# Combine weights of a mixture-of-experts block spread over partitions by DMA in place of a selection matmul

## The chip, the cores and the metric

One core of one Trainium2 chip. The metric is the device time of one execution in microseconds, less is better; times given are of single executions, or the median of several. The engines are TensorE (PE; its weight loads are listed as PEld), VectorE (DVE), ScalarE (ACT), GpSimd (POOL) and SyncE (SP), whose queue here only issues DMAs.

## The reference

A transformer block on x of shape (8, 512, 128), fp32: layer norm, chunk-masked attention with 16 heads of 8, an output projection, a residual with layer norm, then the routed feed-forward part, and again a residual with layer norm. The part that the change touches:

```python
weights, idx = _gate(xf, gate_w, gate_b)                 # top 2 of 16 experts, from the top 2 of 4 groups
combine = (one_hot(idx, 16) * weights[..., None]).sum(1) # [tokens, 16], two entries a row are not zero
h1 = einsum('td,edi->tei', xf, We1) + be1                # 16 experts, inner width 64
h3 = einsum('td,edi->tei', xf, We3) + be3
h = silu(h1) * h3
yo = einsum('tei,eid->ted', h, We2) + be2
y = einsum('te,ted->td', combine, yo)
z = silu(xf @ ws1 + bs1) * (xf @ ws3 + bs3) @ ws2 + bs2  # shared part, inner width 128
out = x + layernorm(y + z)
```

All 16 experts are computed for all tokens, and the combine weight of a token and an expert scales that expert's hidden values before the down projection.

## The kernel before

The kernel has two stages. The first (to about 443 us) is the attention of all 8 batches, with the norms, the router's logits and the softmax and top-k of the router between its instructions. The second, the expert stage, runs over the 8 batches of 512 tokens and within each over 9 units: unit 0 is the shared part (inner width 128), units 1 to 8 are pairs of experts (2 x 64). A unit's tiles are 128 inner columns on the partitions by 512 tokens. fp32 products are made of three fp32r matmuls (high x high, low x high, high x low; `three_pass`, L396 to L399).

One unit p of batch b, with the lines of the kernel before:

- PE, `unit` (L597): three matmuls into `ps_h1`, three into `ps_h3`; for p >= 1 a seventh, L615, that multiplies a constant 0/1 matrix `sel` with the transposed combine weights `cT` (32 rows: the high and the low parts of 16 experts) and so puts the two experts' weights on their 64 partitions each, in a PSUM bank `ps_c`. Then `down` (L624) of the unit two back: three matmuls into `ps_y`, and at unit 1 two more, L631 and L632, for the experts' output biases.
- ACT: `silu_tile` (L830) reads `ps_h1`; `hidden_hi` (L837) rounds the finished hidden tile of the unit before to fp32r.
- DVE, `hidden` (L1156): for p >= 1 L1167, (ps_h3 + bias) * silu into `gated`, then L1170, times `ps_c`, into `hbuf`; unit 0 has L1164 only.
- POOL, `hidden_lower` (L1367): the low part of the hidden tile.

Once a batch: DVE copies the next batch's weights and their low part into `comb` (L1057, L1059), PE transposes them (L648), ACT copies them to `cT` (L847); the batch before is evacuated (L841), transposed (L641), normed and stored. `cT` and the transposed activations `xfT_hi`, `xfT_lo` have two buffers each, `silu`, `gated` and `hbuf` three. PE runs ahead of the others by at most two units through the PSUM banks.

The order on each engine is written out by hand, and semaphores carry every dependence. SP's queue is one list in order: `place_group` in the attention stage (it copies keys and queries between partitions; L324, L326, and four pairs of L333 and L336, L333 reading 8 partitions of `qk_split` twice each into 16), `save_xf` (activations to DRAM), then for each batch `store_out` and `load_xf` for a later batch. The constants come in one transfer (L303), of which `sel` is 512 KB of 658 KB, and ACT rounds `sel` to fp32r once (L765).

Of the kernel before, what the change touches and what calls it, by code (L numbers as in the profile page):

```python
# [38 lines left out]
P = 128  # L39
# [60 lines left out]

IDENT, MASK, SEL, TRI, REV = 0, P, 2 * P, 2 * P + (NP - 1) * P, 2 * P + (NP - 1) * P + EG * EG
ONES = REV + E
# [19 lines left out]
def shape_constants():  # L122

    c = np.zeros((P, NCONST), np.float32)
    c[:, IDENT:IDENT + P] = np.eye(P)
    q, k = np.arange(P)[:, None], np.arange(P)[None, :]
    allowed = (k // CHUNK > q // CHUNK) | ((k // CHUNK == q // CHUNK) & (k <= q))
    c[:, MASK:MASK + P] = np.where(allowed, 0.0, MASKED)
    for p in range(NP - 1):
        for col in range(P):  # L130
            for half in range(2):
                c[half * E + 2 * p + col // INTER, SEL + p * P + col] = 1.0
    c[:, TRI:TRI + EG * EG] = (np.arange(EG)[None, :] < np.arange(EG)[:, None]).astype(np.float32).reshape(1, -1)
    c[:, REV:REV + E] = E - np.arange(E)
    for j in range(HG):
        c[ROWS + j, ONES + j] = c[ROWS + HG + j, ONES + j] = 1.0
    return c


def block_kernel(nc, x, w_attn, cols, w13, w2, b13, gate_w, rows, be2, const, out):  # L140
    ctx = ExitStack()
    with ctx:
# [10 lines left out]
        mask_bf = sb("mask_bf", [P, P], BF16)  # L153
        sel = sb("sel", [2 * E, (NP - 1) * P], F32R)
        wa = sb("wa", [P, 4, C])
# [8 lines left out]
        be = sb("be", [2 * E, C])  # L164
        be_hi = sb("be_hi", [2 * E, C], F32R)
        be_lo = sb("be_lo", [2 * E, C], F32R)
        w13_hi = sb("w13_hi", [P, 2, NP, P], F32R)
# [48 lines left out]
        h_lo = [kmf[:, 3 + i, :] for i in range(3)]  # L216
        cT = [kmf[0:2 * E, 6 + i, :] for i in range(2)]
        comb = sb("comb", [P, NT, 2 * E])
        comb_all = sb("comb_all", [P, B * NT, E])
# [12 lines left out]
        ps_h3 = [ps_a[1][:, 512 * i:512 * i + 512] for i in range(2)]  # L232
        ps_c = ps_b

# [7 lines left out]
        weights_hi, weights_lo = sem("weights_hi"), sem("weights_lo")  # L242
        operands_cleared, ones_placed, half_set = sem("operands_cleared"), sem("ones_placed"), sem("half_set")
        scores_ready, maxes_done = sem("scores_ready"), sem("maxes_done")
# [20 lines left out]
        xf_saved, combine_ready, comb_hi, km_zeroed = sem("xf_saved"), sem("combine_ready"), sem("comb_hi"), sem("km_zeroed")  # L265
        xf_in = [sem("xf_in0"), sem("xf_in1")]
        wait_carrier = [sem("wait_carrier_dve"), sem("wait_carrier_pool")]
        out_ready, stored = sem("out_ready"), sem("stored")
# [27 lines left out]
        def _(sp):  # L296
# [71 lines left out]
            save_xf(B - 2, use_number(LAST, "xfT"))  # L368
            load_xf(2, 0)
            save_xf(LAST, use_number(B, "xfT"))  # L370
            sp.wait_ge(xf_saved, 32 * B + 1)

            with sp.Fori(0, B // 2 - 2) as i:
                store_out(i * 2)
                load_xf(i * 2 + 3, 1)
                store_out(i * 2 + 1)
                load_xf(i * 2 + 4, 0)
            store_out(B - 4)
            load_xf(B - 1, 1)
            for b in range(B - 3, B):  # L380
                store_out(b)
            sp.wait_ge(stored, 16 * B + 1)
# [3 lines left out]
        def _(pe):  # L386
# [210 lines left out]
            def unit(b, p, par, down_prev):  # L597

                q = b * NP + p
                odd = (par + p) % 2  # L600
                if p == 0:
                    pe.wait_ge(xf_in[odd], 32 * (b // 2) + 32 if isinstance(b, int) else (b - odd) * 16 + 32)
                xs_hi, xs_lo = xfT_hi[odd][:, :], xfT_lo[odd][:, :]
                early = isinstance(q, int) and q < 2
                if not early:
                    pe.wait_ge(silu_done, q - 1)
                three_pass(ps_h1[par], w13_hi[:, 0, p, :], w13_lo[:, 0, p, :], xs_hi, xs_lo
                           ).then_inc(h1_ready, 1)
                if not early:
                    pe.wait_ge(h_done, q - 1)  # L610
                last = three_pass(ps_h3[par], w13_hi[:, 1, p, :], w13_lo[:, 1, p, :], xs_hi, xs_lo)
                if p >= 1:
                    if p == 1:
                        pe.wait_ge(cT_ready, b + 1)
                    last = nc.tensor.matmul(ps_c[par][:, :], sel[:, P * (p - 1):P * p], cT[b_parity(b, par, p)],  # L615
                                            start=True, stop=True)
                last.then_inc(h3_ready, 1)
                if down_prev:
                    down(b if p >= 2 else b - 1, (p - 2) % NP, par)
# [4 lines left out]
            def down(b, p, par):  # L624
                q = b * NP + p
                if p == 0 and not (isinstance(b, int) and b == 0):
                    pe.wait_ge(y_evacuated, b)
                pe.wait_ge(h_split, q + 1)
                if p == 1:
                    c = cT[b_parity(b, par, p)]  # L630
                    nc.tensor.matmul(ps_y[:, :], be_hi[:, :], c, start=False, stop=False)  # L631
                    nc.tensor.matmul(ps_y[:, :], be_lo[:, :], c, start=False, stop=False)  # L632
                last = three_pass(ps_y[:, :], w2_hi[:, p, :], w2_lo[:, p, :], h_hi[p % 3], h_lo[p % 3],
                                  start=p == 0, stop=p == NP - 1)
                last.then_inc(down_done, 1)
# [8 lines left out]
            def c_transposes(b):  # L644

                pe.wait_ge(combine_ready, b + 1)
                for t in range(NT):
                    last = nc.tensor.transpose(ps_m[0:2 * E, P * t:P * t + P], comb[:, t, :], ident)  # L648
                last.then_inc(cT_in_psum, 1)
# [59 lines left out]
        def _(act):  # L709
# [49 lines left out]
            def split_experts(part):  # L759

                if part == 0:
                    act.wait_ge(w_in, 32)
                    for dst, src in ((gw_hi, gw[:, :]), (be_hi[:, :], be[:, :])):
                        nc.scalar.activation(dst, src, ACT.Identity).then_inc(weights_hi, 1)
                    nc.scalar.activation(sel[:, :], cst[0:2 * E, SEL:TRI], ACT.Identity).then_inc(weights_hi, 1)  # L765
                dst, _, src = third(part)
                nc.scalar.activation(dst, src, ACT.Identity).then_inc(weights_hi, 1)
# [75 lines left out]
            def evacuate_c(b, parity):  # L843
                if not (isinstance(b, int) and b < 2):
                    act.wait_ge(down_done, (b - 1) * NP)
                act.wait_ge(cT_in_psum, b + 1)
                nc.scalar.activation(cT[parity], ps_m[0:2 * E, :], ACT.Identity).then_inc(cT_ready, 1)  # L847

# [37 lines left out]
        def _(dve):  # L886
# [77 lines left out]
            def split_experts(part):  # L964

                dve.wait_ge(weights_hi, 4 + part)
                if part == 0:
                    for dst, src, hi in ((gw_lo, gw[:, :], gw_hi), (be_lo[:, :], be[:, :], be_hi[:, :])):
                        nc.vector.tensor_tensor(dst, src, hi.bitcast(F32), ALU.subtract
                                                ).then_inc(weights_lo, 1)  # L970
# [81 lines left out]
            def combine(b):  # L1052
# [3 lines left out]
                c = comb_all[:, batch_of(b, NT), :]  # L1056
                nc.vector.tensor_copy(comb[:, :, 0:E].bitcast(F32R), c).then_inc(comb_hi, 1)  # L1057
                dve.wait_ge(comb_hi, b + 1)
                nc.vector.tensor_tensor(comb[:, :, E:2 * E].bitcast(F32R), c, comb[:, :, 0:E], ALU.subtract  # L1059
# [96 lines left out]
            def hidden(b, p, par):  # L1156

                q = b * NP + p
                dve.wait_ge(silu_done, q + 1)
                dve.wait_ge(h3_ready, q + 1)  # L1160
                if not (isinstance(q, int) and q < 3):
                    dve.wait_ge(h_split, q - 2)
                if p == 0:
                    nc.vector.scalar_tensor_tensor(hbuf[0], ps_h3[par], b13c[:, 1, 0:1], silu[0], ALU.add, ALU.mult  # L1164
                                                   ).then_inc(h_done, 1)
                    return
                nc.vector.scalar_tensor_tensor(gated[p % 3], ps_h3[par], b13c[:, 1, p:p + 1], silu[p % 3],  # L1167
                                               ALU.add, ALU.mult).then_inc(gated_done, 1)
                dve.wait_ge(gated_done, b * (NP - 1) + p)
                nc.vector.tensor_tensor(hbuf[p % 3], ps_c[par][:, :], gated[p % 3], ALU.mult).then_inc(h_done, 1)  # L1170

# [65 lines left out]
        def _(pool):  # L1237
# [110 lines left out]
            pool.wait_ge(ones_placed, 2)  # L1348
            inverse_deviation(0, 1)
            for g in range(2, G):  # L1350
                clear_operand(g)
# [77 lines left out]
```

## Time and profile before

| | us |
|---|---|
| runs, device time | 668.64, 670.86, 672.06 |
| median | 670.86 |
| span of the profiled execution, first to last instruction | 667.2 |

The profiled execution's device time is not listed apart from its span; the median lies 3.7 us above the span. The expert stage is about 224 us of the span, from 443 us on.

A page's and a view's rows are read so: L12 is line 12 of the kernel; a group of instructions has its output and inputs by the program's names, shapes as partitions x elements, the count, then busy us and mean ns of one, then the idle time of that engine just before them and what ended most of it. Slices are fortieths of the span, in tenths of busy time. DMA packets are the pieces in which the 16 DMA engines move data; those under 512 B in the stretches shown are the small packets that end a transfer on an engine, or rows of small inputs. Matmuls overlap in the pipeline, so the distance of their starts tells their cost, not their listed length.

### The profile page before, as it was taken

How to read it: one execution, taken by the hardware profiler on the slowest of the kernel's cores; microseconds unless marked ns; L12 is line 12 of the kernel's file. 1: busy time of each engine (PE TensorE's matmuls, PEld its weight loads, DVE VectorE, ACT ScalarE, POOL GpSimd, SP SyncE). 2: the span in 40 equal slices, each digit the busy share in tenths (PEclk: the TensorE clock that was granted, in tenths of full speed). 3: DMA queues.
4: the chain of work that ended last, by engine and by line, in shares of the span. 5: the costliest groups of instructions: out<-in, count | busy, mean ns of one | idle time of the engine just before them, and what ended most of it. 6: DMA issues, size and time to landing. Idle time of an engine off the chain costs nothing.

```text
span 667.2 us, 12435 instructions
## 1 busy us (share of the span) xinstructions
PE 617.0 (92%) x3688; PEld 383.9 (58%) x3688; DVE 472.8 (71%) x949; ACT 361.6 (54%) x641; POOL 306.2 (46%) x446
## 2 busy tenths in 40 slices
PE   3588999999999999999999998689999799999993
PEld 3354555656655655565656655356776466666662
DVE  3776767877867867877867878945778855665664
ACT  2056766756656656656656656434455344444441
POOL 5624343633633643643642633524554344554553
PEclk9999999999989989999999999689999999999998
DMA  8311211221121121221121140000110101101001
GB/s 271 86 33 25 48 25 38 36 57 38 32 56 37 34 55 33 38 55 36 34 55 38 33 119 1 0 32 0 33 59 21 48 1 47 49 0 47 16 0 32
DMA packets 20718, 28.35 MB, mean 42 GB/s; under 512 B 4273, under 2 KB 9041, under 8 KB 20561
## 3 DMA queue, kind: packets, MB, share of 16 engines
q1 hardware_dynamic: 20688, 28.00, 17.3%
q8 instruction: 14, 0.23, 0.1%
q14 instruction: 16, 0.12, 0.1%
HBM read 9.11 MB, written 6.29 MB: 23 GB/s over the span
## 4 chain that ended last, share of the span: by engine, by line
PE 71%; DVE 12%; POOL 6%; issue 5%; ACT 4%; DMA 1%; SPq 0%; POOLq 0%; ACTq 0%; DVEq 0%
PE ps_b L470 12%; PE ps_o L486 11%; PE ps_a L437 10%; PE ps_a L397 4%; PE ps_a L399 4%; PE ps_a L398 4%; PE ps_a L440 4%; DVE negmax L933 4%; PE ps_o L397 4%; PE ps_b L615 3%; PE ps_m L496 2%; DVE after L900 2%; PE ps_o L399 2%; PE ps_o L398 2%; POOL rstd L1250 2%
## 5 line engine op out<-in xcount | busy, mean ns | idle before, releaser
L747 ACT ACTIVATE pt<-ps_b 128x512 f32<-128x512 f32 (+1 forms) x352 | 191.7, 558 | 127.9 <-PE ps_b L470 124.1
L933 DVE TENSOR_REDUCE negmax<-ps_a 128x2 f32<-128x1024 f32 (+2 forms) x192 | 196.8, 1040 | 43.6 <-PE ps_a L440 41.5
L470 PE MATMUL ps_b<-qd,km 104*128 104x256 f32 (+3 forms) x512 | 168.3, 388 | 5.5 <-ACT pt L747 4.3
L1367 POOL TENSOR_TENSOR km<-pt,km 128x512 fp32r<-128x512 f32 x72 | 93.2, 1294 | 110.9 <-ACT km L837 109.9
L470 PEld LDWEIGHTS ps_b<-qd,km 104*128 104x128 f32 x512 | 85.1, 195 | 74.7 <-ACT pt L747 37.4
L437 PE MATMUL ps_a<-km,qd 96*128 96x512 f32 (+1 forms) x352 | 115.1, 402 | 9.8 <-DMA km<-qk_split 6.6
L1273 POOL TENSOR_SCALAR_AFFINE_SELECT pt<-pt 64x512 f32<-64x512 f32 x128 | 88.9, 694 | 75.9 <-ACT pt L747 56.1
L486 PE MATMUL ps_o<-pt,vaug 128*32 128x512 f32 (+3 forms) x1024 | 99.1, 462 | 2.3 <-POOL pt L1278 2.3
L830 ACT ACTIVATE pt<-ps_a,b13c 128x512 f32<-128x512 f32 x72 | 49.5, 689 | 81.4 <-PE ps_a L399 80.6
L1167 DVE SCALAR_TENSOR_TENSOR pt<-ps_a,b13c,pt 128x512 f32<-128x512 f32 x64 | 48.0, 750 | 53.3 <-PE ps_b L615 45.1
L437 PEld LDWEIGHTS ps_a<-km,qd 96*128 96x128 f32 x352 | 63.4, 199 | 14.9 <-issue 6.7
L440 PE MATMUL ps_a<-mask_bf,ident_bf 128*128 128x128 bf16 (+2 forms) x352 | 63.8, 257 | 0.0
L397 PE MATMUL ps_a<-xfT_hi,w_hi 128*128 128x512 f32 x144 | 60.1, 417 | 2.2 <-DVE pt L1170 2.2
L1289 POOL TENSOR_SCALAR shift<-negmax 128x16 fp32r<-128x16 f32 x32 | 7.2, 224 | 114.1 <-DVE negmax L933 114.1
L399 PE MATMUL ps_a<-xfT_hi,w_lo 128*128 128x512 f32 x144 | 58.2, 404 | 0.0
L398 PE MATMUL ps_a<-xfT_lo,w_hi 128*128 128x512 f32 x144 | 57.8, 401 | 0.0
L837 ACT ACTIVATE km<-pt 128x512 fp32r<-128x512 f32 x72 | 44.7, 621 | 12.4 <-DVE pt L1170 11.7
L440 PEld LDWEIGHTS ps_a<-mask_bf,ident_bf 128*128 128x128 bf16 x352 | 22.2, 101 | 47.1 <-issue 47.1
L1170 DVE TENSOR_TENSOR pt<-ps_b,pt 128x512 f32<-128x512 f32 x64 | 44.2, 691 | 2.2
L397 PE MATMUL ps_o<-km,w_hi 128*128 128x512 f32 x72 | 35.2, 489 | 4.5 <-POOL km L1367 4.5
L486 PEld LDWEIGHTS ps_o<-pt,vaug 128*32 128x32 f32 x1024 | 20.9, 109 | 31.2 <-issue 25.0
L1278 POOL MEMSET pt<- 64x512 f32 x64 | 33.2, 519 | 10.2 <-POOL pt L1273 10.2
(148 smaller groups left out, 868.2 us busy)
## 6 DMA issues: line engine op xcount, KB each, us to landing
qd<-qk_split SPq DMA_DIRECT2D x32, 128.0 KB
km<-qk_split SPq DMA_DIRECT2D x128, 32.0 KB
qd<-qk_split SPq DMA_DIRECT2D x32, 64.0 KB
km<-qk_split SPq DMA_DIRECT2D x128, 16.0 KB
xfT_kept<-xfs_hi SPq DMA_DIRECT2D x8, 256.0 KB, 2.1
xfT_kept<-xfs_lo SPq DMA_DIRECT2D x8, 256.0 KB, 2.2
xfT_hi<-xfT_kept SPq DMA_DIRECT2D x8, 256.0 KB, 3.1
xfT_lo<-xfT_kept SPq DMA_DIRECT2D x8, 256.0 KB, 3.4
```

The source lines that it names most:

```text
L397: nc.tensor.matmul(dst, lhs_hi, rhs_hi, start=start, stop=False)
L398: nc.tensor.matmul(dst, lhs_hi, rhs_lo, start=False, stop=False)
L399: return nc.tensor.matmul(dst, lhs_lo, rhs_hi, start=False, stop=stop)
L437: nc.tensor.matmul(bank[:, :, 0:width], qd[0:ROWS, g, P * t:P * t + P], km[0:ROWS, g, js[0]:js[-1] + 1, P * t:T], start=True, stop=False)
L440: last = nc.tensor.matmul(bank[:, :, 0:P], ident_bf[:, :], mask_bf[:, :].unsqueeze(1).broadcast_to([P, len(js), P]), start=False, stop=True)
L470: last = nc.tensor.matmul(bank[:, i * width:i * width + width], km[0:ROWS_SHIFTED, g, j, P * k:P * k + P], qd[0:ROWS_SHIFTED, g, 0:width], ...
L486: last = nc.tensor.matmul(ps_o[32 * j:32 * j + VW, 0:width], vaug[:, k, HG * g + j, :], pt[:, k, j, T - width:T], start=k == NT - 1, stop= ...
L747: nc.scalar.activation(pt[:, k, heads[0]:heads[0] + len(heads), T - width:T], src, ACT.Exp).then_inc(exps_done, 1)
L830: nc.scalar.activation(silu[p % 3], ps_h1[par], ACT.Silu, bias=b13c[:, 0, p:p + 1]).then_inc(silu_done, 1)
L933: nc.vector.tensor_reduce(negmax[:, g % 2, t, heads[0]:heads[0] + len(heads)], src, AX.X, ALU.max, negate=True).then_inc(maxes_done, 1)
L1273: nc.gpsimd.affine_select(out=v, in_=v, compare_op=ALU.is_ge, fill=0.0, base=0, pattern=[[0, 2], [0, HG], [1, CHUNK]], channel_multiplier= ...
L1367: nc.gpsimd.tensor_tensor(h_lo[p % 3], hbuf[p % 3], h_hi[p % 3].bitcast(F32), ALU.subtract).then_inc(h_split, 1)
```

## The change

The combine weights are no longer put on their 64 partitions by a matmul. They are kept a second time as plain fp32, transposed with the rest (`comb` now has 128 columns, in 32 to 47 the fp32 copy, the rest zero), and copied by ScalarE to `cf`, 16 partitions (32 to 47) by 512 tokens. From there SP issues for each unit 1 to 8 of each batch one DMA that reads the pair's two rows 64 times each into `cb[p - 1]`, 128 x 512 fp32 in SBUF. There is one such buffer for each of the 8 units, and `cf` has two. VectorE first multiplies `cb` into `silu` (from SBUF), then adds the bias to `ps_h3` and multiplies. The two bias matmuls and `cT` are padded to 128 rows; `sel`, its constants and its rounding go. SP's list per batch is now: the load of the next batch's activations, the next batch's first seven tiles, the store of the batch before, the eighth tile.

```diff
@@ SP
-            load_xf(2, 0)
+            def spread_c(b, parity, first, after_last):
+                for p in range(first, after_last):
+                    if isinstance(b, int) and b == 0:
+                        sp.wait_ge(c_kept, 1)
+                    elif p == 1 or p > 3:
+                        sp.wait_ge(h_done, (b - 1) * NP + (max(p, 3) + 1))
+                    pair = cf[parity][2 * (p - 1):2 * p, :]
+                    sp.dma_start(cb[p - 1], pair.unsqueeze(1).broadcast_to([2, INTER, T])).then_inc(cb_in[p - 1], 16)
+            def batch_transfers(b, parity):
+                if not (isinstance(b, int) and (b == 0 or b == LAST)):
+                    load_xf(b + 1, 1 - parity)
+                if not (isinstance(b, int) and b == LAST):
+                    spread_c(b + 1, 1 - parity, 1, 8)
+                if not (isinstance(b, int) and b == 0):
+                    store_out(b - 1)
+                if not (isinstance(b, int) and b == LAST):
+                    spread_c(b + 1, 1 - parity, 8, NP)
+            spread_c(0, 0, 1, NP)
+            for b in range(2):
+                batch_transfers(b, b % 2)
             save_xf(LAST, use_number(B, "xfT"))
             sp.wait_ge(xf_saved, 32 * B + 1)
             with sp.Fori(0, B // 2 - 2) as i:
-                store_out(i * 2)
-                load_xf(i * 2 + 3, 1)
-                store_out(i * 2 + 1)
-                load_xf(i * 2 + 4, 0)
+                batch_transfers(i * 2 + 2, 0)
+                batch_transfers(i * 2 + 3, 1)
+            for b in range(B - 2, B):
+                batch_transfers(b, b % 2)
+            store_out(LAST)
@@ PE, unit
-                last = three_pass(ps_h3[par], w13_hi[:, 1, p, :], w13_lo[:, 1, p, :], xs_hi, xs_lo)
-                if p >= 1:
-                    if p == 1:
-                        pe.wait_ge(cT_ready, b + 1)
-                    last = nc.tensor.matmul(ps_c[par][:, :], sel[:, P * (p - 1):P * p], cT[b_parity(b, par, p)],
-                                            start=True, stop=True)
-                last.then_inc(h3_ready, 1)
+                three_pass(ps_h3[par], w13_hi[:, 1, p, :], w13_lo[:, 1, p, :], xs_hi, xs_lo).then_inc(h3_ready, 1)
@@ ACT, evacuate_c
-                nc.scalar.activation(cT[parity], ps_m[0:2 * E, :], ACT.Identity).then_inc(cT_ready, 1)
+                nc.scalar.activation(cf[parity], ps_m[2 * E:3 * E, :], ACT.Identity).then_inc(c_kept, 1)
+                nc.scalar.activation(cT[parity], ps_m[:, :], ACT.Identity).then_inc(cT_ready, 1)
@@ DVE, combine and hidden
+                nc.vector.tensor_copy(comb[:, :, 2 * E:3 * E], c).then_inc(combine_ready, 1)
...
+                gate = silu[p % 3]
+                if p >= 1:
+                    dve.wait_ge(cb_in[p - 1], b * 16 + 16)
+                    gate = gated[p % 3]
+                    nc.vector.tensor_tensor(gate, cb[p - 1], silu[p % 3], ALU.mult).then_inc(gated_done, 1)
+                    dve.wait_ge(gated_done, b * (NP - 1) + p)
                 dve.wait_ge(h3_ready, q + 1)
...
-                nc.vector.scalar_tensor_tensor(gated[p % 3], ps_h3[par], b13c[:, 1, p:p + 1], silu[p % 3],
-                                               ALU.add, ALU.mult).then_inc(gated_done, 1)
-                dve.wait_ge(gated_done, b * (NP - 1) + p)
-                nc.vector.tensor_tensor(hbuf[p % 3], ps_c[par][:, :], gated[p % 3], ALU.mult).then_inc(h_done, 1)
+                nc.vector.scalar_tensor_tensor(hbuf[p % 3], ps_h3[par], b13c[:, 1, p:p + 1], gate, ALU.add, ALU.mult
+                                               ).then_inc(h_done, 1)
@@ POOL, start
+            for padded in (be_hi[:, :], be_lo[:, :], comb[:, :, :].rearrange("p t e -> p (t e)")):
+                nc.gpsimd.memset(padded.bitcast(F32), 0.0).then_inc(padding_cleared, 1)
+            pool.wait_ge(padding_cleared, 3)
```

## Rows read from the trace of the kernel before

**Rows 1.** The page: the span, and busy us (share) x instructions by engine.
```profile
span 667.2 us, 12435 instructions
PE 617.0 (92%) x3688; PEld 383.9 (58%) x3688; DVE 472.8 (71%) x949; ACT 361.6 (54%) x641; POOL 306.2 (46%) x446
```

**Rows 2.** Timeline of SP's queue: start us, us, what, out<-in, count.
```profile
552.83 0.41 SPq L357 DMA_DIRECT2D out<-pt  x1
...
577.99 0.41 SPq L357 DMA_DIRECT2D out<-pt  x1
```

**Rows 3.** Windows of two batches: busy us of each engine, granted clock, DMA share, GB/s.
```profile
core 0: us, PE busy (x) PEld busy (x) DVE busy (x) ACT busy (x) POOL busy (x), PEclk, DMA share, GB/s
552.83:577.99 25.16, 25.16 (x100) 17.04 (x100) 15.56 (x32) 12.13 (x21) 12.88 (x11) 1.00 0.11 32
577.99:603.00 25.01, 25.01 (x99) 16.91 (x99) 15.56 (x32) 11.98 (x20) 12.87 (x11) 1.00 0.11 31
```

**Rows 4.** Timeline of units 0, 1 and the start of 2 of one batch.
```profile
553.93 0.40 PE L397 MATMUL ps_a<-xfT_hi,w_hi 128*128 128x512 f32 x1
...
556.02 0.40 PE L397 MATMUL ps_a<-xfT_hi,w_hi 128*128 128x512 f32 x1
...
557.52 0.18 PEld L615 LDWEIGHTS ps_b<-km,sel 32*128 32x128 f32 x1 [0.36 <-issue]
...
557.94 0.19 PEld L397 LDWEIGHTS ps_o<-km,w_hi 128*128 128x128 f32 x1 [0.24 <-issue]
...
558.74 0.40 PE L397 MATMUL ps_a<-xfT_hi,w_hi 128*128 128x512 f32 x1
```

**Rows 5.** Groups by line.
```profile
L615 PE MATMUL ps_b<-km,sel 32*128 32x512 f32 x64 | 31.4, 491 | 0.0
...
L1170 DVE TENSOR_TENSOR pt<-ps_b,pt 128x512 f32<-128x512 f32 x64 | 44.2, 691 | 2.2
...
L1137 DVE TENSOR_TENSOR wa_lo<-wa,wa_hi 128x512 fp32r<-128x512 f32 x1 | 0.7, 692 | 1.7 <-ACT wa_hi L808 1.7
...
L1057 DVE CAST comb<-comb_all 128x64 fp32r<-128x64 f32 (+1 forms) x8 | 2.9, 359 | 0.0
```

**Rows 6.** The chain that ended last, to 60 us: start us, us, what.
```profile
4.36 4.10 DMA b13c<-in_b
...
42.98 0.95 ACT sel L765
```

**Rows 7.** DMA view of 553.5 to 560 us: a store and two loads.
```profile
DMA packets 816, 0.79 MB, mean 121 GB/s; under 512 B 48, under 2 KB 560, under 8 KB 816
...
q1 hardware_dynamic: 816, 0.79, 42.1%
...
xfT_hi<-xfT_kept SPq DMA_DIRECT2D x1, 256.0 KB, 3.1
```

**Rows 8.** DMA view of 435.5 to 438 us: two saves of 128 rows, fortieths.
```profile
GB/s 131 197 393 492 328 360 393 426 360 360 393 426 295 393 459 393 295 393 459 393 328 393 230 99 0 0 0 0 0 0 0 0 0 0 0 0 0 0 0 0
DMA packets 288, 0.52 MB, mean 210 GB/s; under 512 B 32, under 2 KB 32, under 8 KB 288
```

**Rows 9.** Timeline: a key broadcast's issue, and the first transposed weights' copy.
```profile
316.81 0.71 SPq L333 DMA_DIRECT2D km<-qk_split  x1
...
442.67 0.59 ACT L847 ACTIVATE km<-ps_m 32x512 fp32r<-32x512 f32 x1 [1.27 <-PE ps_m L648]
```

**Rows 10.** DMA view of 318.15 to 318.83 us: that key broadcast's packets.
```profile
DMA packets 24, 0.03 MB, mean 48 GB/s; under 512 B 8, under 2 KB 8, under 8 KB 24
...
q1 hardware_dynamic: 24, 0.03, 34.3%
```

**Rows 11.** Timeline: matmuls at half the clock, and the last gating operation.
```profile
434.81 0.63 PE L398 MATMUL ps_a<-xfT_lo,w_hi 128*128 128x512 f32 x1
...
435.23 0.63 PE L399 MATMUL ps_a<-xfT_hi,w_lo 128*128 128x512 f32 x1
...
653.53 0.75 DVE L1167 SCALAR_TENSOR_TENSOR pt<-ps_a,b13c,pt 128x512 f32<-128x512 f32 x1 [0.64 <-ACT pt L830]
```

## What I expect of the change, and why

> **What bounds the kernel now.** I read the page's busy times and slices first, then the windows of single batches, then the timeline inside one batch. TensorE is busy 92% of the span, VectorE 71% [rows 1]. In the expert stage, from about 443 us to the end, the SP queue issues one output store per batch, 25.16 us apart [rows 2], and in such a batch TensorE is busy for all 25.16 us, VectorE 15.56, ScalarE 12.13, GpSimd 12.88, the DMA engines 11% [rows 3]. So this stage is TensorE's, and everything else has room. Inside it a unit without a selection matmul (unit 0) goes from one first up-projection matmul to the next in 556.02 - 553.93 = 2.09 us, one with it takes 558.74 - 556.02 = 2.72 us [rows 4]. The one extra matmul of 512 columns costs 0.63 us: it and the weight load behind it each start after an idle stretch of the weight loader, 0.36 and 0.24 us [rows 4], which the other nine matmuls don't have.
>
> **Removed.** 64 selection matmuls (8 pairs, 8 batches) [rows 5]: 64 x 0.63 = 40.3 us, all on TensorE and so on the path. VectorE keeps two operations a unit: the product that read the PSUM bank of the selection (691 ns) becomes one from SBUF, at the 692 ns of the one SBUF product of that shape [rows 5]; that is nothing, and VectorE has 9 us a batch to spare. The ScalarE copy of the selection matrix (0.95 us, on the chain) and 512 KB of the constants' load go; that load ends shortly before the batch of small loads on which GpSimd waits 4.1 us on the chain [rows 6]. 512 KB at some 390 GB/s [rows 8] would be 1.3 us. Together I take 2 us off the head, between 0 and 2.5, because three memsets are added to GpSimd there.
>
> **Added and cheap.** One VectorE copy of 64 columns (0.36 us) and one ScalarE copy of the transposed weights (0.59 us) a batch, 8 of each [rows 5, 9]: hidden in engines that are about half idle. Padding the transposes and the two bias matmuls to 128 rows changes no column count: nothing. A GpSimd memset of comb and two small ones: in the head, counted above.
>
> **Added and dear: the transfers.** Each unit's 128 x 512 fp32 tile, 256 KB in 128 packets of 2 KB, is now filled by a DMA that reads two adjacent rows of SBUF, each 64 times. There are 64 of these. Two things in the trace price them.
> How many DMA engines take part: each engine posts one small packet at the end of its part. Three 128-row transfers post 48 small packets, 16 each [rows 7]; the broadcast of the keys (8 source rows onto 16 rows) posts 8 [rows 10]. So 8 source rows use 8 engines; 2 source rows should use 2. One engine moves 2 KB in about 84 ns (16 engines at 387 GB/s, the mean of the full slices [rows 8]). With two engines, a transfer takes at least 64 x 84 ns = 5.4 us.
> What the source side gives: the key broadcast moves its 16 packets of 2 KB in 0.68 us at 48 GB/s, and its packets took 34.3% x 16 x 0.68 / 16 = 0.233 us each [rows 10], not 0.084. Eight engines reading eight adjacent rows deliver what two engines deliver alone. So four adjacent rows give one engine's rate, and a pair that lies inside four such rows gives one engine's rate too, not two: 24 GB/s, or 10.9 us for 256 KB. That has the start of a short transfer in it; less one packet of 84 ns it is 0.60 us and 27.5 GB/s, or 9.5 us. I take the middle, 10.2 us a transfer. The lower end for the whole question is 5.4 us (no sharing), and below that stands the two engines' own rate; proportional sharing (two of eight rows, 12 GB/s, 21 us) is the upper end, and speaks against itself because one engine reads one row at a time and gets 24 GB/s in the store [rows 8].
> The Trainium skill says the same of both: "DMA: Bandwidth & Descriptors", section "Why a DMA increments its semaphore by 16 and not by 1", lets the slowest dimension of the access pattern set the engine count, and its "Rules for kernel authors" warn of a leading dimension under 16. "SBUF — State Buffer", section "Door 1: The DMA port swizzle", puts four adjacent partitions behind one port of 27.2 GB/s; the pairs start at partition 32, two to a port. By that figure a transfer is estimated at 9.6 us and the whole about 38 us shorter than mine. The count of small packets and the 48 GB/s agree with both pages; that two rows alone share one port no row here shows.
>
> Eight transfers a batch are then 82 us on the two engines, where TensorE would need 25.16 - 8 x 0.63 = 20.1 us. The transfers set the pace. The turning point is 2.5 us a transfer. All transfers go down one queue in order, and it never runs dry: with 8 tiles the next batch's transfers are released as units are consumed (units 1 to 3 after unit 3, the others after their own), so some five or more wait at any time. The queue also carries the batch's two loads and one store: 42.1% x 6.5 us = 2.7 us of each engine [rows 7]; seven such batches make 19 us. SP's order is moved as well: the load for the next batch, then seven tiles, the store, the eighth tile. A load so stands behind about eight tiles and lands just before its batch; the wait of TensorE at unit 0 costs nothing, since the tile for unit 1 is 10 us behind. In one place the queue does run dry: SP waits for the last batch's saved activations to land after batch 1's list, with everything ahead of it in the queue, and only then issues again. That costs one issue-to-land latency of 1.35 us (issue at 316.81, packets from 318.15 [rows 9, 10]) and one save, 3.5 us in all.
>
> **The sum**, against the profiled execution: the scaled weights of batch 0 stand in SBUF at 442.67 + 0.59 = 443.3 [rows 9], 2 earlier by the head, first packet 1.35 later: 442.6. Then 64 x 10.2 = 655. Other traffic 19, the dry place 3.5. After the last tile: the product 0.7, and what follows the last gating operation in the kernel before, 667.2 - 653.5 = 13.7 [rows 1, 11], with 1 us for a slower TensorE clock: 15.5. Span 442.6 + 655 + 19 + 3.5 + 15.5 = 1136. The span is 667.2 and the median of the three runs 670.86, so 3.7 us lie outside it or between executions: **1140 us**.
> TensorE's clock doesn't matter to this: at 1.2 GHz a matmul follows the last in 435.23 - 434.81 = 0.42 us [rows 11], so a unit's nine are 3.8 us inside a 10.2 us step.
>
> **Rivals.**
> Two engines at their own rate (chance 0.09): either the source side doesn't share between two rows, or the two engines drift two tiles apart and so read from different groups of rows. 442.6 + 64 x 5.4 + 38 = 826, so 830 us. For it: the trace has no two-row transfer. Against: the 48 GB/s.
> The other side, transfers hidden (0.04): the pieces are spread so that a tile takes under 2.5 us, by more engines and a source that gives more than two engines' rate. TensorE bounds again: 670.9 - 40.3 - 2 = 629 us. For it: 256 KB with 128 source rows lands in 3.1 us [rows 7]. Against: both counts above; more engines alone don't help if the source rows give 24 GB/s. That the builder turns the broadcast into something else than 64 reads of a row, so that the change isn't what it says, ends here too.
> Reads of one row by turns (0.03): proportional sharing, 21 us a tile, some 1850 us.
> Transfers limited by the shared source rows (0.84): my forecast. Its own range: 9.5 us a tile gives 1095, 10.9 gives 1185; a partial drift of the two engines takes it lower. I give 1060 to 1200, which leaves the three rivals and a little of this case out, 2 in 10.
>
> Faster by over 0.5% (3.4 us, about what a measurement can tell from no change): 0.04. Within it: 0.01, since it would need a tile price just at the turning point. Slower: 0.95.
>
> **What would show it.** Issues of the tiles: time to land far over 10 us as they queue. Waits: VectorE's product waiting for the DMA of that tile some 7 us a unit; TensorE's busy share of the stage near a quarter to a half and its clock at 1.2 GHz for stretches. DMA: a share near 2/16 and about 25 GB/s through the stage, 8 tiles adding 16 small packets a batch. Packets of 2 KB at about 160 ns; 84 ns would mean the first rival. A small-packet count of 16 a tile would mean that the engine count was misread. The first 440 us should be as before but for about 2 us. The prediction is wrong if the stage's batches take near 20 us, or if a tile's cost is not 10 us.

## The result, and the profile after

The changed kernel takes 1087.36 us (median; 1076.70 to 1091.31, 4 runs), the kernel before 671.46 (668.64 to 673.73, 4 runs): 1.617 times as long, 95% interval 1.606 to 1.627. The prediction was 1140, from 1060 to 1200.

The page of the changed kernel: span, busy times, then two rows of slices, the chain's shares, and the group that waits most.

```profile
span 1084.6 us, 12478 instructions
PE 700.0 (65%) x3624; PEld 432.5 (40%) x3624; DVE 478.2 (44%) x957; ACT 366.7 (34%) x648; POOL 304.5 (28%) x449
...
PEclk9999999999999998755666675655665665765755
DMA  6211212121212220111111112111112112112111
...
DMA 42%; PE 29%; SPq 12%; DVE 8%; issue 5%; POOL 2%; ACT 2%; ACTq 0%; POOLq 0%; DVEq 0%
...
L1179 DVE TENSOR_TENSOR pt<-km,pt 128x512 f32<-128x512 f32 x64 | 44.4, 694 | 449.0 <-DMA km<-pt 449.0
```

The span grew by 417 us, and VectorE's new product (L1179) waits 449 us for the tiles' DMA: 64 waits of 7 us. TensorE falls from 92% [rows 1] to 65%, with more idle time in the last 24 of 40 slices, where the granted clock is 0.5 to 0.8 as well. The DMA engines look nearly idle at a tenth, but that share is spread over sixteen: in this stage two of them are busy all the time.

The window of one batch in the middle, and the DMA view of 500 to 501.6 us, in batch 0's tiles.

```profile
758.50:839.00 80.50, 35.08 (x91) 22.55 (x91) 16.40 (x34) 12.96 (x21) 12.66 (x11) 0.61 0.16 39
```

```profile
DMA packets 21, 0.04 MB, mean 26 GB/s; under 512 B 1, under 2 KB 1, under 8 KB 21
## 3 DMA queue, kind: packets, MB, share of 16 engines
q1 hardware_dynamic: 21, 0.04, 12.4%
```

This batch is 80.5 us where it was 25.16 [rows 3] (the next one is 75.0, and the mean is 77.5). A share of 12.4% is two engines of sixteen; 12.4% x 16 x 1.6 us over 20 data packets is 159 ns each, against 84 for a packet whose engine is not held up [rows 8]. Two engines together move one 2 KB packet per 80 ns, 25.6 GB/s.

VectorE's product marks when a tile has landed. The timeline near the start, late, and at the end:

```profile
459.66 0.69 DVE L1179 TENSOR_TENSOR pt<-km,pt 128x512 f32<-128x512 f32 x1 [8.11 <-DMA km<-pt]
...
470.06 0.69 DVE L1179 TENSOR_TENSOR pt<-km,pt 128x512 f32<-128x512 f32 x1 [8.07 <-DMA km<-pt]
...
942.47 0.69 DVE L1179 TENSOR_TENSOR pt<-km,pt 128x512 f32<-128x512 f32 x1 [6.03 <-DMA km<-pt]
952.55 0.69 DVE L1179 TENSOR_TENSOR pt<-km,pt 128x512 f32<-128x512 f32 x1 [8.60 <-DMA km<-pt]
960.45 0.69 DVE L1179 TENSOR_TENSOR pt<-km,pt 128x512 f32<-128x512 f32 x1 [6.42 <-DMA km<-pt]
...
1069.72 0.69 DVE L1179 TENSOR_TENSOR pt<-km,pt 128x512 f32<-128x512 f32 x1 [6.05 <-DMA km<-pt]
```

The first tiles are 10.4 us apart; late ones are 10.1 and 7.9 us apart in turn. The mean over all tiles is (1069.72 - 459.66) / 63 = 9.68 us, all other traffic included. That is less than 128 packets of 80 ns, 10.24 us, and is the first thing to explain. The second is the head: the first score maxima stand at 28.83 us in the changed kernel's timeline and at 24.79 in the one of before, though nothing was added in front of them but three short memsets.

### The profile page after: what moved, and what is told of

Read it like the earlier page. It is cut to its first block, busy times and chain, and to the rows that moved or that the text cites. A ratio compares the mean times of both kernels' runs of the same rounds, so it can differ in the third digit from the quotient of the medians.

```text
span 1084.6 us, 12478 instructions
## 1 busy us (share of the span) xinstructions
PE 700.0 (65%) x3624; PEld 432.5 (40%) x3624; DVE 478.2 (44%) x957; ACT 366.7 (34%) x648; POOL 304.5 (28%) x449
## 4 chain that ended last, share of the span: by engine, by line
DMA 42%; PE 29%; SPq 12%; DVE 8%; issue 5%; POOL 2%; ACT 2%; ACTq 0%; POOLq 0%; DVEq 0%
DMA km<-pt 40%; PE ps_b L488 7%; PE ps_o L504 7%; PE ps_a L455 6%; SPq L376 5%; DVE negmax L947 3%; PE ps_a L458 2%; SPq L355 2%; SPq L350 2%; PE ps_m L514 1%; DVE after L914 1%; DMA xfT_kept<-xfs_lo 1%; POOL rstd L1265 1%; PE ps_m L422 1%; PE ps_b L471 1%
## 5 line engine op out<-in xcount | busy, mean ns | idle before, releaser
L415 PE MATMUL ps_a<-xfT_hi,w_hi 128*128 128x512 f32 x144 | 89.7, 623 | 262.2 <-DVE pt L1184 170.4
L1179 DVE TENSOR_TENSOR pt<-km,pt 128x512 f32<-128x512 f32 x64 | 44.4, 694 | 449.0 <-DMA km<-pt 449.0
L415 PEld LDWEIGHTS ps_a<-xfT_hi,w_hi 128*128 128x128 f32 x144 | 39.8, 276 | 296.6 <-DVE pt L1184 195.1
L416 PE MATMUL ps_a<-xfT_lo,w_hi 128*128 128x512 f32 x144 | 78.6, 546 | 0.0
L417 PE MATMUL ps_a<-xfT_hi,w_lo 128*128 128x512 f32 x144 | 77.4, 537 | 0.0
L415 PE MATMUL ps_o<-km,w_hi 128*128 128x512 f32 x72 | 47.3, 657 | 35.5 <-POOL km L1385 35.4
L1184 DVE SCALAR_TENSOR_TENSOR pt<-ps_a,b13c,pt 128x512 f32<-128x512 f32 x72 | 54.1, 751 | 27.2 <-PE ps_a L417 20.7
L415 PEld LDWEIGHTS ps_o<-km,w_hi 128*128 128x128 f32 x72 | 19.0, 265 | 67.9 <-POOL km L1385 62.7
L417 PEld LDWEIGHTS ps_a<-xfT_hi,w_lo 128*128 128x128 f32 x144 | 40.8, 283 | 11.5
L416 PEld LDWEIGHTS ps_a<-xfT_lo,w_hi 128*128 128x128 f32 x144 | 41.6, 289 | 6.0
```

The costliest lines, as they stand in the source:

```text
L415: nc.tensor.matmul(dst, lhs_hi, rhs_hi, start=start, stop=False)
L416: nc.tensor.matmul(dst, lhs_hi, rhs_lo, start=False, stop=False)
L417: return nc.tensor.matmul(dst, lhs_lo, rhs_hi, start=False, stop=stop)
```

## The experiments

The diffs show the lines that carry each experiment, with "..." where lines lie between them; semaphore counts, tile widths and evacuations that follow from them are left out. Experiments 1 to 7 were executed once each, 8 and 9 four times (medians are given).

**1. The pair's rows 64 partitions apart.**

```diff
-cf = [ptf[2 * E:3 * E, 12 + i, :] for i in range(2)]
+cf = [ptf[:, 12 + i, :] for i in range(2)]
...
-nc.vector.tensor_copy(comb[:, :, 2 * E:3 * E], c)
+nc.vector.tensor_copy(comb[:, :, 32:32 + E // 2], halves[:, :, :, 0])
+nc.vector.tensor_copy(comb[:, :, 96:96 + E // 2], halves[:, :, :, 1])
...
-pair = cf[parity][2 * (p - 1):2 * p, :]
+pair = cf[parity][32 + p - 1:96 + p:64, :]
```

> The changed kernel with one thing altered: the two source rows of a pair lie 64 partitions apart (rows 32 to 39 and 96 to 103 instead of neighbours within 32 to 47); still 2 DMA engines, 128 packets of 2 KB a tile, the same results. Theory (source rows that lie behind one outlet of SBUF share one engine's rate): each engine now reads at its own rate, packets take 84 ns instead of 160, a tile 64 x 84 ns = 5.4 us, and the time falls from 1087 us to 449 + 64 x 5.4 + 19 + 3.5 + 15 = 832 us. Rival A (reading one row over and over costs 160 ns a packet wherever the row lies): nothing changes, 1075 to 1095 us. Rival B (only rows that are direct neighbours disturb each other) also gives 832 here and is told apart by the next run.

Measured: 819.73 us. Its DMA view of 600 to 601.6 us:

```profile
DMA packets 39, 0.08 MB, mean 50 GB/s; under 512 B 0, under 2 KB 0, under 8 KB 39
## 3 DMA queue, kind: packets, MB, share of 16 engines
q1 hardware_dynamic: 39, 0.08, 13.1%
```

The same two engines with the same packets move twice as much, 13.1% x 16 x 1.6 / 39 = 86 ns a packet, and most tiles are 5.3 us apart (5.57 in the mean). Reading a row over and over isn't what costs; where the two rows lie is.

**2. The rows 32 partitions apart.** As experiment 1, with 64 and 96 in place of 32 and 96.

> The same with the pair's rows 32 partitions apart (rows 64 to 71 and 96 to 103). The Trainium skill's page SBUF - State Buffer, section Door 1: The DMA port swizzle, puts partitions that differ by 32 behind the same port. Theory with that map: as the changed kernel, packets near 160 ns, about 1087 us (1060 to 1110). Rival B (only neighbours disturb each other): 84 ns and 832 us.

Measured: 1121.42 us. So it isn't neighbourhood: rows 32 apart (64 to 71 and 96 to 103) disturb each other as neighbours do, rows 64 apart (32 to 39 and 96 to 103) don't. This is the map of the Trainium skill, "SBUF — State Buffer", section "Door 1: The DMA port swizzle", and the trace agrees at 25.6 GB/s a port where the page gives 27.2. The time came 11 us over the range given: tiles are 10.26 us apart in the mean here, 9.68 in the changed kernel. The layout has four consecutive tiles behind one port, the changed kernel's two.

**3. Four source rows behind one port, four engines.** Each expert's row is kept twice; a tile's DMA reads four neighbouring rows 32 times each.

```diff
-nc.vector.tensor_copy(comb[:, :, 2 * E:3 * E], c)
+nc.vector.tensor_copy(comb[:, :, 2 * E:4 * E].rearrange("p t (e r) -> p t e r", r=2), c.unsqueeze(3).broadcast_to([P, NT, E, 2]))
...
-pair = cf[parity][2 * (p - 1):2 * p, :]
-sp.dma_start(cb[p - 1], pair.unsqueeze(1).broadcast_to([2, INTER, T]))
+four = cf[parity][4 * (p - 1):4 * p, :]
+sp.dma_start(cb[p - 1], four.unsqueeze(1).broadcast_to([4, INTER // 2, T]))
```

> The changed kernel with each expert's row kept twice, so that a tile's DMA has 4 source rows (4 neighbouring partitions, each read 32 times) and runs on 4 engines. Theory (the source side is the limit): packets take about 4 x 80 = 320 ns, a tile stays near 10 us and the time near 1087 us (1060 to 1130). Rival C (the number of engines is the limit): 4 engines at 160 ns a packet make 5.1 us a tile and some 815 us, at 84 ns 2.7 us and some 660 us.

Measured: 819.68 us, at the number of the rival. The theory as I had put it fell. But the tiles don't come evenly, as four engines at a fixed rate would bring them; VectorE's products in its timeline:

```profile
458.70 0.69 DVE L1180 TENSOR_TENSOR pt<-km,pt 128x512 f32<-128x512 f32 x1 [8.54 <-DMA km<-pt]
468.41 0.69 DVE L1180 TENSOR_TENSOR pt<-km,pt 128x512 f32<-128x512 f32 x1 [7.37 <-DMA km<-pt]
476.87 0.69 DVE L1180 TENSOR_TENSOR pt<-km,pt 128x512 f32<-128x512 f32 x1 [6.98 <-DMA km<-pt]
482.96 0.69 DVE L1180 TENSOR_TENSOR pt<-km,pt 128x512 f32<-128x512 f32 x1 [4.12 <-DMA km<-pt]
487.51 0.69 DVE L1180 TENSOR_TENSOR pt<-km,pt 128x512 f32<-128x512 f32 x1 [2.58 <-DMA km<-pt]
```

9.7, 8.5, 6.1, 4.6 us: the first tile goes at a single port's rate, the next ones faster. Later steps lie between 1.9 and 9.5 us, apart from one of 14.4 where the queue ran dry, and the mean is 5.46. New theory: a DMA's parts on different engines are not held together. Each engine goes on to its part of the next tile as soon as it is done, so with several tiles queued the engines get out of step, stand in different tiles, and read behind different ports. A tile here has a port for itself, so a small lead is enough.

**4 and 5. One tile at a time.** To hold the engines together, SP waits for each tile to land before it issues the next: once with the four rows of experiment 3, once with the changed kernel's pair. SP's loop over the batches is written out in both, in the same order.

```diff
 sp.dma_start(cb[p - 1], ...).then_inc(cb_in[p - 1], 16)
+sp.wait_ge(cb_in[p - 1], b * 16 + 16)
```

> Each expert's row kept twice, 4 source rows and 4 DMA engines a tile, and SP waits for each tile to land before it issues the next, so no two tiles are under way together. Theory (one outlet of 4 neighbouring rows gives one 2 KB packet per 80 ns, whatever the number of engines; without the wait the engines run apart over tiles of different rows, which hides it): packets near 320 ns, 128 x 80 ns = 10.2 us a tile plus about 2 us of latency, tiles 12 to 12.5 us apart, in all about 449 + 64 x 12.3 + 15 = 1250 us (1220 to 1300). Rival (four engines really are twice as fast as two): tiles 4.7 to 7.2 us apart, 770 to 930 us.

> The changed kernel (2 neighbouring rows, 2 engines a tile) with the same wait for each tile. Theory: the two engines can't run apart, all packets of the tiles at 160 ns, 10.2 + 2 us a tile, tiles as far apart as with four rows and four engines (12 to 12.5 us), about 1250 us. The changed kernel's own 9.7 us a tile is explained by the engines running apart; if tiles come out at 11.7 us or less (9.7 + 2), that explanation is wrong.

Measured: 1249.61 us with four engines, 1232.90 with two. Products in the timeline of the one with four, then of the one with two:

```profile
458.55 0.69 DVE L1178 TENSOR_TENSOR pt<-km,pt 128x512 f32<-128x512 f32 x1 [8.52 <-DMA km<-pt]
470.62 0.69 DVE L1178 TENSOR_TENSOR pt<-km,pt 128x512 f32<-128x512 f32 x1 [9.73 <-DMA km<-pt]
482.88 0.69 DVE L1178 TENSOR_TENSOR pt<-km,pt 128x512 f32<-128x512 f32 x1 [10.78 <-DMA km<-pt]
```

```profile
460.34 0.69 DVE L1177 TENSOR_TENSOR pt<-km,pt 128x512 f32<-128x512 f32 x1 [8.11 <-DMA km<-pt]
472.16 0.69 DVE L1177 TENSOR_TENSOR pt<-km,pt 128x512 f32<-128x512 f32 x1 [9.48 <-DMA km<-pt]
483.91 0.69 DVE L1177 TENSOR_TENSOR pt<-km,pt 128x512 f32<-128x512 f32 x1 [10.28 <-DMA km<-pt]
```

They are 12.1 to 12.3 and 11.8 us apart, nearly the same for four engines and for two, and evenly to the end (12.0 to 12.6 and 11.7 to 12.5, up to 13 where a load or a store passes, 16 at one place). The shorter steps are gone, and with them all of experiment 3's gain: four engines of one tile get no more from one port than two. The DMA view of 602 to 603.28 us with four engines says it too:

```profile
DMA packets 16, 0.03 MB, mean 26 GB/s; under 512 B 0, under 2 KB 0, under 8 KB 16
## 3 DMA queue, kind: packets, MB, share of 16 engines
q1 hardware_dynamic: 16, 0.03, 23.2%
```

26 GB/s, four engines busy, 23.2% x 16 x 1.28 / 16 = 297 ns a packet. The 11.8 us lie below the 12 to 12.5 that I had written, and only just above the 11.7 that was to speak against the theory. But that bound took 2 us for the wait, and the trace has a better number. DMA view of 482 to 486 us of the kernel with two engines, GB/s by fortieths of 0.1 us:

```profile
GB/s 41 41 20 20 20 41 20 20 20 41 20 20 20 41 0 0 0 0 0 0 0 0 0 0 0 0 0 0 0 20 20 41 20 20 20 41 20 20 20 41
```

Between two tiles the port stands still for 1.5 us. 11.8 less 1.5 leave 10.3 us of port time a tile, 128 packets of 80 ns, where a tile took 9.68 us with all other traffic in it when the tiles were queued. So the bound would rightly have been 9.7 + 1.5 = 11.2 us, and the theory passes it clearly.

In the changed kernel itself the steps can be seen. DMA view of 941 to 971 us, GB/s by fortieths of 0.75 us:

```profile
GB/s 49 49 27 27 27 25 25 27 25 22 25 27 25 25 27 27 22 27 27 25 25 25 46 49 52 46 27 27 22 27 22 27 27 22 27 22 27 27 22 27
```

The rate is 22 to 27 GB/s, and once every two tiles about 50 for some 3 us. My reading: the leading engine has passed on to a pair behind the next port, the other has not (the view doesn't tell the engines apart). It repeats each second tile because two tiles share a port. Of the 9,984 packets of 2 KB in the trace from 448 to 1069.8 us 3,456 took under 130 ns; 1,792 packets are loads and saves of activations, so at least 1,664 tile packets went at the single rate, and 1,664 x (160 - 84) ns over two engines is 63 us. The same count bears the reading out in the other kernels: 2,336 in experiment 2, where four tiles share a port, and 1,900, almost only the activations, in experiment 5, where no two tiles are under way together.

**6. The tiles filled once.** All batches use batch 0's tiles; the 56 later transfers are left out.

```diff
 def batch_transfers(b, parity):
-    if not (isinstance(b, int) and b == LAST):
-        spread_c(b + 1, 1 - parity, 1, 8)
...
-    if not (isinstance(b, int) and b == LAST):
-        spread_c(b + 1, 1 - parity, 8, NP)
...
-dve.wait_ge(cb_in[p - 1], b * 16 + 16)
+dve.wait_ge(cb_in[p - 1], 16)
```

> The changed kernel with the tiles filled for batch 0 only; all later batches use batch 0's combine weights, so the output of batches 1 to 7 is another. It shows the change without its transfers. Theory: TensorE bounds the expert stage again at 25.16 - 8 x 0.63 = 20.1 us a batch; 667.2 + 4.4 (the head is 4.4 us later in the changed kernel's trace) - 40.3 + 8 (batch 0 still waits for its tiles at 10 us each, less what it hides) gives a wide 630 to 700, and the batches from 3 on are 20.1 us apart. Rival D (the added VectorE wait and product, not the transfers, hold the stage): batches stay above 25 us.

Measured: 718.95 us, above the range; batch 0's own tiles hold it until 527 us, and the later batches are not 20.1 us long. Windows from one store's issue to the next, two steady batches:

```profile
612.98:635.76 22.78, 21.13 (x93) 15.98 (x92) 17.11 (x34) 13.05 (x21) 13.54 (x12) 1.00 0.12 35
635.76:658.55 22.79, 21.13 (x93) 15.96 (x92) 17.33 (x34) 12.97 (x21) 13.51 (x12) 1.00 0.11 35
```

So the transfers hold the stage at 80 us a batch, but without them only 2.3 us a batch are won, not 5. TensorE is no longer always busy. VectorE's busy time grew from 15.56 [rows 3] to 17.3 us, of which one copy more explains some 0.2, and GpSimd's by 0.6 with the same work. The product from SBUF takes 0.89 us in the mean, up to 1.82. What TensorE waits for is GpSimd's low part of the hidden tile, twice in each of these batches; its timeline:

```profile
614.61 0.50 PE L411 MATMUL ps_o<-km,w_hi 128*128 128x512 f32 x1 [0.62 <-POOL km L1381]
...
632.29 0.50 PE L411 MATMUL ps_o<-km,w_hi 128*128 128x512 f32 x1 [0.99 <-POOL km L1381]
```

**7. The product from SBUF alone.** The kernel of experiment 9 below, with VectorE's second product reading a constant SBUF tile instead of the PSUM bank (its output is another).

```diff
-nc.vector.tensor_tensor(hbuf[p % 3], ps_c[par][:, :], gated[p % 3], ALU.mult)
+nc.vector.tensor_tensor(hbuf[p % 3], xall[:, 0:NT, :].rearrange("p t c -> p (t c)"), gated[p % 3], ALU.mult)
```

> The kernel with the padded selection matmul, but VectorE's second product reads an SBUF tile (x of batch 0) in place of the PSUM bank, so its output is another; the same matmuls, waits and operation counts. Theory (a VectorE product with both inputs in SBUF and GpSimd's subtraction hold each other up): single products take up to 1.8 us as in the two kernels with the tiles in SBUF, mean 0.85 to 0.9 us instead of 0.69, and batches are 0.5 to 2 us longer than 22.1, in all 655 to 668 us. Rival (the 22.8 us batches there come from the order of the operations, product before bias): product at 0.69 us and 653 us.

Measured: 661.72 us beside 653.35 of the kernel it is made from. The groups of the two products, experiment 9's first, then this one's:

```profile
L1171 DVE TENSOR_TENSOR pt<-ps_b,pt 128x512 f32<-128x512 f32 x64 | 44.3, 691 | 2.2
```

```profile
L1171 DVE TENSOR_TENSOR pt<-xall,pt 128x512 f32<-128x512 f32 x64 | 72.3, 1130 | 2.2
```

One operand moved from PSUM to SBUF turns 691 ns into 1130 in the mean, more than I had written, and a batch goes from 22.1 to 23.1 us. The rival, the order of the operations, is out: the order is that of the kernel before. The timeline of this run shows what holds the product up:

```profile
562.38 1.28 POOL L1372 TENSOR_TENSOR km<-pt,km 128x512 fp32r<-128x512 f32 x1 [1.31 <-ACT km L838]
...
562.86 1.35 DVE L1171 TENSOR_TENSOR pt<-xall,pt 128x512 f32<-128x512 f32 x1
```

GpSimd's subtraction ends at 563.66, the product at 564.21, 0.55 us later. So it goes throughout the run: of the 48 products that began while such a subtraction ran, 46 end 0.54 to 0.56 us behind its end, however long it still had to go; of the other 16 all but one take 0.69 us. In experiment 9's kernel, with one operand in PSUM, 51 products began beside a subtraction and all took 0.69 us. In the changed kernel the product has both inputs in SBUF and takes 694 ns, but there 63 of 64 run with nothing of GpSimd's beside them; the 64th takes 0.81. The one row of such a product that I had priced it by [rows 5] stood in the head, with GpSimd between two operations.

**8. Through DRAM, and the head.** The 16 rows of a batch are written to DRAM (32 KB), and each tile is filled by two DMAs, one for each expert, from a row of DRAM onto 64 partitions. SP's loop is written out.

```diff
+sp.wait_ge(c_kept, b + 1)
+sp.dma_start(cf_kept[batch_of(b, 1), :, :].rearrange("a e t -> (a e) t"), cf[parity]).then_inc(c_in_dram, 16)
+sp.wait_ge(c_in_dram, b * 16 + 16)
...
-pair = cf[parity][2 * (p - 1):2 * p, :]
-sp.dma_start(cb[p - 1], pair.unsqueeze(1).broadcast_to([2, INTER, T])).then_inc(cb_in[p - 1], 16)
+for half in range(2):
+    e = 2 * (p - 1) + half
+    one = cf_kept[batch_of(b, 1), e:e + 1, :].rearrange("a e t -> (a e) t")
+    sp.dma_start(cb[p - 1][INTER * half:INTER * (half + 1), :], one.broadcast_to([INTER, T])).then_inc(cb_in[p - 1], 16)
```

> The changed kernel with the 16 fp32 rows first written to DRAM (32 KB a batch) and each tile filled by two DMAs, one an expert, from one row of DRAM to 64 partitions, 16 engines each. Theory: neither the source rows nor the engine count limit, a tile takes 1 to 1.5 us of the queue, the transfers are hidden and the time is that of the kernel with its tiles filled once without its slow first batch: 22.8 us a batch, 672 + 4.4 - 8 x (25.1 - 22.8) = 658 us (645 to 680). Rival (reading one row 64 times is slow from DRAM too): above 750 us.

Measured: 663.54 us, 0.985 of the kernel before (0.980 to 0.990): with the rows read from DRAM by sixteen engines the idea of the change wins a little. The source and the number of engines changed together here; experiment 1 shows that rows behind two ports with two engines are not enough. A half tile lands in 2.9 us, the transfers stay ahead of VectorE (it waits 1.4 us for them in all), and batches are 22.9 us, as with the tiles filled once.

The head was tried on this kernel. In the changed kernel's timeline GpSimd's first clearing and VectorE's first normalisation lie side by side:

```profile
6.96 1.80 POOL L1351 MEMSET km<- 128x2048 f32 x1
...
7.31 5.38 DVE L914 TENSOR_SCALAR xn<-xall,mv,rstd 128x128 f32<-128x128 f32 x4
...
10.81 1.80 POOL L1351 MEMSET km<- 128x2048 f32 x1
```

The normalisation ends at 12.69 us, just behind the third of GpSimd's operations in a row (12.61). The trace of the kernel before held a hint of it, farther on, where the next normalisation runs beside the same three operations of GpSimd (19.33 to 24.99 us):

```profile
19.31 5.76 DVE L900 TENSOR_SCALAR xn<-xall,mv,rstd 128x128 f32<-128x128 f32 x4 [2.21 <-POOL rstd L1250]
```

In the kernel before, the clearing began at 8.57 us, after the small loads [rows 6], when the normalisation (7.54 us, 1.11 long) was nearly through. One wait more for GpSimd:

```diff
+pool.wait_ge(xn_ready, 1)
 clear_operand(0)
 clear_operand(1)
```

> The kernel that goes through DRAM, with one wait more: GpSimd begins to clear the key operand only when VectorE has normalised batch 0. Theory: in the changed kernel the constants land 1.6 us earlier, GpSimd's memset of 1.8 us then starts beside VectorE's first normalisation, which takes 5.4 us instead of 1.1, and everything behind is 4.1 to 4.4 us later; with the wait the first score maxima start at 24.8 us again or a little before (28.8 without), and the time falls from 663.5 to about 659.5 us (655 to 662). Rival (the later head comes from something else, the padding memsets or the load order): the maxima stay at 28.8 us and the time at 663.

Measured: 659.01 us, 0.983 (0.977 to 0.990). Times alone can't tell it from the kernel without the wait; its timeline can:

```profile
7.30 1.11 DVE L922 TENSOR_SCALAR xn<-xall,mv,rstd 128x128 f32<-128x128 f32 x4
8.57 1.80 POOL L1359 MEMSET km<- 128x2048 f32 x1 [1.84 <-DVE xn L922]
...
24.56 3.52 DVE L955 TENSOR_REDUCE negmax<-ps_a 128x2 f32<-128x1024 f32 x3 [2.40 <-PE ps_a L466]
```

The normalisation takes 1.11 us again, and the first maxima come at 24.56 us, with the padding memsets still there. They stood at 28.72 without the wait. The 4.2 us of the timeline agree with the 4.5 between the two medians.

**9. The selection matmul kept and padded to 128 rows.** The kernel before, with zero rows added to `sel`, `cT`, `comb` and the bias weights.

```diff
-sel = sb("sel", [2 * E, (NP - 1) * P], F32R)
+sel = sb("sel", [P, (NP - 1) * P], F32R)
...
-cT = [kmf[0:2 * E, 6 + i, :] for i in range(2)]
+cT = [kmf[:, 6 + i, :] for i in range(2)]
-comb = sb("comb", [P, NT, 2 * E])
+comb = sb("comb", [P, NT, P])
```

> The kernel before, with the selection matmul kept and only padded from 32 rows to 128 (sel, cT, comb and the bias matmuls' weights with zero rows). Theory: of the 0.63 us that a selection matmul costs, 0.23 is its 512 columns and 0.40 the idle weight loader around a matmul of another height; padded it costs 0.23, batches go from 25.1 to 21.9 us, in all 671.5 - 64 x 0.40 = 646 us (640 to 655). Rival (the 0.40 us belong to the wait and the bank, not to the height): no change, 668 to 674 us.

Measured: 653.35 us, 0.970 of the kernel before (0.966 to 0.975), the fastest here. Its timeline around a selection matmul:

```profile
574.37 0.40 PE L397 MATMUL ps_a<-xfT_hi,w_hi 128*128 128x512 f32 x1
...
575.54 0.19 PEld L615 LDWEIGHTS ps_b<-km,sel 128*128 128x128 f32 x1
...
575.87 0.19 PEld L397 LDWEIGHTS ps_o<-km,w_hi 128*128 128x128 f32 x1
...
576.70 0.40 PE L397 MATMUL ps_a<-xfT_hi,w_hi 128*128 128x512 f32 x1
```

Neither weight load has an idle stretch before it now; in the kernel before they had 0.36 and 0.24 us [rows 4]. The unit takes 576.70 - 574.37 = 2.33 us where it took 2.72, so the selection matmul costs 0.24 instead of 0.63. A batch takes 22.12 us instead of 25.16. 7 us of what I expected are missing: batches are 0.2 us longer than reckoned, the first three, with the rest of the attention and the router in them, win less, and this execution's attention stage is 2.75 us behind at the save of activations that stands at 389.64 us in the kernel before, for which no run shows a reason.

## Why the prediction was right

Direction, mechanism and size held: two engines a tile, one port, 82 us a batch (77.5 in the mean), TensorE waiting, its granted clock 0.61 in the batch shown, the time of the stage set by the tiles. Against the sum's span of 1136 us the measured 1084.6 is 51 lower: the stage 57 lower, the first packet 6 later. Step by step:

**The price of a tile, 10.2 us: right for a tile alone.** The port gives a packet per 80 ns. Eight rows that delivered 48 GB/s [rows 10] had been read as 85 ns or, less the start, as 74; that the middle hit was in part luck. It is luck too that 9.5 or 9.6 us a tile, the low readings, would have come nearer to 1087: the tiles averaged 9.68 by the drift, not by a faster port. The reason given, four neighbouring rows at one engine's rate, was half of the rule: experiment 2 shows that 32 apart shares as well.

**64 tiles one after the other, 655 us: the step that was mis-sized.** From the first packet (449.0) to the last product (1069.7) are 621 us, where the sum had 655 + 19 + 3.5 = 678. (64 x 10.2 is 653; the 655 is 64 x 10.24, 128 packets of 80 ns.) The packets at single rate account for some 63. I had named it, "a partial drift of the two engines takes it lower", and given it no price; experiments 3, 4 and 5 show that the engines run apart, and the counts of packets what it is worth.

**Other traffic 19 us, the dry place 3.5 us: near.** The dry place stretched one interval of tiles from some 9.6 to 15.2 us, so 5.6. What is left for the traffic is 621 + 63 - 655 - 6 = 23 us.

**The head, 2 us won: wrong, 4.4 lost.** The first tile was issued at 447.7 us, the sum had 441.3. I took the constants' load off the chain and didn't ask what the engine that waited for it would then run beside: GpSimd's memset and VectorE's normalisation (experiment 8). The three memsets that I had watched are harmless: with them in place the first maxima stand at 24.56 us there.

**The tail, 15.5 us**: 1084.6 - 1069.7 = 14.9. Of the 3.7 us outside the span 2.8 were there between this span and the median.

**The product from SBUF, "that is nothing": wrong, and hidden.** At 10 us a unit it never showed (694 ns in the changed kernel), but a version with the tiles in time pays for it: 22.8 us a batch instead of 20.1. Experiment 7 shows 1.0 us a batch for the operand alone; how the rest of the 2.7 divides, no run shows. So the rival of the other side, 629 us for hidden transfers, was priced too low; with the transfers hidden it measured 663.5 and 659.0.

**The rival at 830 us** (two engines at their own rate) was the right number for another layout: 819.7 with the rows 64 apart.

## What to carry to other kernels

Before a DMA that reads few SBUF rows many times, count the ports behind its source rows, not the bytes or the engines' busy share: one port gives a 2 KB packet per 80 ns here. The costliest part of an instruction may be what it does to its neighbours: 0.39 of the selection matmul's 0.63 us was a change of height, and padding with zeros won more than taking the matmul out did in any version tried. An operand moved from PSUM to SBUF can make a product wait for GpSimd's operation beside it. An earlier load can put side by side what was apart before: clearing operations of 1.8 us then cost 4 here.

## What the runs showed of the hardware that I had not expected

- Engines of one DMA run out of step over the queued DMAs behind it. With 4 engines and a port for each tile that took a tile from 10.3 us of port time to 5.5 in the mean (819.7 against 1249.6 us, of which 1.5 us a tile are the gap that the wait leaves between tiles).
- SBUF rows 32 partitions apart share a port, 64 apart don't: 1121.4 and 819.7 us.
- A VectorE product with both inputs in SBUF beside a busy GpSimd: 1130 ns in the mean, 691 with one input in PSUM. One that starts beside GpSimd's subtraction ends 0.55 us behind it.
- A normalisation of 1.11 us took 5.38 beside GpSimd's memset, tensor_scalar and second memset, and ended with the last of them.
- Weight loads around a matmul of 32 rows between those of 128 stand still for 0.36 and 0.24 us.
